# Six of eight hidden tiles transposed by the DMA queue from SBUF to SBUF instead of by TensorE, and one base for both roots

## The chip, the core and the metric

The kernel runs on one core of a Trainium2 chip. The metric is device microseconds (us) of one execution; lower is better. The engines that work here are TensorE (PE, with its weight loads PEld), VectorE (DVE), ScalarE (ACT), GpSimd (POOL) and the DMA queue that SyncE (SP) issues.

## What is computed

A gated feed-forward block (8 tiles of 128 tokens, 256 features, 1024 hidden units) with rounded activations and ternary weights behind a conditioned mixing of channels, added to its input:

```python
def _act_quant(x):
    scale = 127.0 / jnp.clip(jnp.max(jnp.abs(x), axis=-1, keepdims=True), 0.0001, None)
    return jnp.clip(jnp.round(x * scale), -128, 127) / scale
def _ternary_quant(w):
    s = jnp.mean(jnp.abs(w))
    return jnp.round(jnp.tanh(w / (s + EPS))) * jnp.arctanh(s)
def _linear_bit(x, w, g):        # _rmsnorm: g * x * rsqrt(mean(x*x) + EPS)
    return jnp.einsum('bsd,od->bso', _act_quant(_rmsnorm(x, g)), _ternary_quant(w))
c = jnp.einsum('bct,bcd->bdt', x, cond_weights[conditions])
h = jax.nn.silu(_linear_bit(c, w1, g1)) * _linear_bit(c, w2, g2)
out = x + _linear_bit(h, w3, g3)
```

## The kernel before

The program is written engine by engine, each with an order of its own and semaphores between them; an engine works its list strictly in order.

**Prologue.** The three weight matrices and x come in on SP's queue, the weights are turned into small integers and transposed on PE, x is mixed with the gathered condition weights, multiplied by its gains, rounded and transposed. POOL makes the arctanh of the three weight scales (`atanh`, L271) and from two of them the factors `x_deq` (L275), for which ACT's first `silu` waits.

**Hidden loop, one tile t of 128 tokens after the other.** PE multiplies into `a_ps` and `v_ps` (`up_a`, `up_v`, L713). ACT makes `gate` = silu(a) (`silu`, L392). DVE makes `hid` = v * gate (`hidden`, L539). ACT sums the squares of hid (`squares`, L399). POOL multiplies hid by the gains, `hg` (L319, tiles 0 to 6; DVE does tile 7 in `gain_last`, L584), and from the sum of squares makes two bases and their two powers, +1/2 and -1/2 (`h_roots`: `h_base` L303 and L305, `h_root` L310). DVE takes the largest magnitude of hg (`peak_of`, L548), makes the step and its reciprocal (`step_of` L554, `scale_of` L562). ACT rounds hg * scale by adding a large constant in float32 (`rounding`, L406; DVE does tile 7 in `rounding_last`, L590), so that the low half of each word of `hr` holds the rounded number as an fp16 pattern. PE transposes these halves into `t_ps` in eight blocks (`h_turn`, L746). DVE subtracts the offset and writes `hq_t` in bf16 (`keep_h`, L569). PE multiplies by the third weights into `y_ps` (`down`, L757). POOL makes the factor `h_deq0` (`h_deq_of`, L296), DVE scales y and adds x (`residual`, L576), SP stores (L191).

**Depth.** hid, hg, hr, hq_t, t_ps, y_ps and the small columns exist twice. POOL's list per tile is hg(t), two bases, roots, h_deq(t-1). DVE's list in round t is hid(t), peak(t-1), residual(t-3), step(t-1), keep_h(t-2), scale(t-1). PE's is up_a(t+1), down(t-3), up_v(t+1), h_turn(t-2). ACT's is silu(t+1), squares(t), rounding(t-1).

Of the kernel before, what the change touches and what calls it, by code (L numbers as in the profile page):

```python
# [34 lines left out]
def adaln_ffn(nc, x, cond, cond_w, w1, g1, w2, g2, w3, g3, out):  # L35
    ctx = ExitStack()
    with ctx:
# [60 lines left out]
        hr = sb("hr", [P, 2, HID])  # L98
        hq_t = sb("hq_t", [P, 2, KH, P], BF16)
        h_ss = sb("h_ss", [P, 2])  # L100
        h_base = sb("h_base", [P, 2, 2])
        h_root = sb("h_root", [P, 2, 2])
        h_peak = sb("h_peak", [P, 2])
        h_step = sb("h_step", [P, 2])
        h_scale = sb("h_scale", [P, 2])
        h_deq0 = sb("h_deq0", [P, 2])
# [38 lines left out]
        hr_ready, ht_ready, hq_ready, y_ready, out_ready = sem("hr_ready"), sem("ht_ready"), sem("hq_ready"), sem("y_ready"), sem("out_ready")  # L145
# [11 lines left out]
        def _(sp):  # L157
# [35 lines left out]

        @block.gpsimd
        def _(pool):
# [93 lines left out]
            def h_deq_of(t):  # L289

                b = slice(t % 2, t % 2 + 1)
                pool.wait_ge(hstep_ready, t + 1)
# [125 lines left out]
        def _(dve):  # L418
# [123 lines left out]
            def peak_of(t):  # L542
                b = slice(t % 2, t % 2 + 1)
# [4 lines left out]
                dve.tensor_reduce(h_peak[:, b], hg[:, t % 2], AX.X, ALU.max, apply_absolute_value=True).then_inc(hpeak_ready, 1)  # L548

            def step_of(t):  # L550
                b = slice(t % 2, t % 2 + 1)
# [4 lines left out]

            def scale_of(t):
                b = slice(t % 2, t % 2 + 1)
# [1 line left out]
                if t >= 2:  # L560
                    dve.wait_ge(hr_ready, t - 1)
                dve.reciprocal(h_scale[:, b], h_step[:, b]).then_inc(hscale_ready, 1)  # L562
# [238 lines left out]
```

## Time and profile before

| | |
|---|---|
| median of 3 runs (lowest, highest) | 76.11 us (76.05, 77.16) |
| the profiled execution | 76.79 us |
| its span (first to last instruction) | 75.1 us |
| busy: DVE, POOL, ACT, PE | 55.4, 51.6, 47.6, 46.1 us |
| mean granted clock of PE, share of full speed | 0.908 |

The span of a profile lies 1.7 us below the time of its own execution.
### The profile page before, as it was taken

What the parts mean: (1) busy time and instruction counts of PE and PEld (TensorE: products, weight loads), DVE (VectorE), ACT (ScalarE), POOL (GpSimd) and SP (SyncE); (2) the same over time, 40 slices, a digit from 0 to 9 for tenths busy, and PEclk for the clock granted to TensorE, in tenths of its full rate; (3) what the DMA queues carried; (4) which work ended last, traced back from release to release, by engine and by line L of the source; (5) the groups of instructions that cost most, each with busy time, mean ns of one, the idle gap of its engine ahead of it and who ended that gap; (6) DMA issues with size and microseconds to landing.
All of it is one profiled execution on the core that took longest, in us unless ns stands there. A gap on an engine that the chain in (4) does not pass through costs nothing.

```text
span 75.1 us, 1062 instructions
## 1 busy us (share of the span) xinstructions
PE 46.1 (61%) x298; PEld 29.8 (40%) x302; DVE 55.4 (74%) x116; ACT 47.6 (63%) x70; POOL 51.6 (69%) x94
## 2 busy tenths in 40 slices
PE   0200507993777154997985398977888462069950
PEld 0200407772457042382621154543535241068730
DVE  0202368469999999958678989979797989996450
ACT  5105417499979985993958959896979874320000
POOL 6878686354548888840889898989999998820100
PEclk9999999999999975559999999999999999755599
DMA  0599999965820000000000000100202020020212
GB/s 0 98 385 346 343 256 280 261 264 150 255 87 0 0 0 4 0 9 0 4 0 0 0 0 4 43 27 13 66 0 70 0 70 0 0 70 0 70 43 97
DMA packets 5369, 6.22 MB, mean 83 GB/s; under 512 B 500, under 2 KB 4980, under 8 KB 5364
## 3 DMA queue, kind: packets, MB, share of 16 engines
q1 hardware_dynamic: 5108, 6.03, 25.6%
q0 software_dynamic: 256, 0.13, 1.0%
q8 instruction: 2, 0.03, 0.2%
q14 instruction: 3, 0.02, 0.1%
HBM read 5.11 MB, written 1.05 MB: 82 GB/s over the span
## 4 chain that ended last, share of the span: by engine, by line
issue 23%; DVE 23%; POOL 22%; DMA 12%; PE 11%; ACT 4%; SPq 0%; POOLq 0%; DVEq 0%
DMA w_sb<-in_L_ffn_w 12%; POOL hg L319 11%; DVE xg L466 6%; PE y_ps L757 6%; DVE x_peak L471 5%; DVE cw_diag L439 3%; PE a_ps L640 3%; PE t_ps L746 3%; POOL h_deq L296 2%; DVE hid L539 2%; ACT hr L406 2%; DVE abs_sum L431 2%; POOL h_root L310 2%; POOL h_base L305 2%; POOL h_base L303 2%
## 5 line engine op out<-in xcount | busy, mean ns | idle before, releaser
L319 POOL TENSOR_TENSOR hg<-hid,g_all 128x1024 f32<-128x1024 f32 x7 | 16.5, 2356 | 3.1 <-DVE hid L539 3.1
L406 ACT ACTIVATE hr<-hg,rounder,h_scale 128x1024 f32<-128x1024 f32 x7 | 8.7, 1242 | 5.7 <-DVE h_scale L562 5.7
L548 DVE TENSOR_REDUCE h_peak<-hg 128x1 f32<-128x1024 f32 x8 | 9.7, 1217 | 2.1 <-POOL hg L319 2.1
L757 PE MATMUL y_ps<-w_t,hq_t 128*128 128x256 bf16 x64 | 9.9, 311 | 2.1 <-DVE hq_t L569 2.0
L713 PE MATMUL v_ps<-w_t,xq_t 128*128 128x512 bf16 x30 | 8.9, 414 | 3.4 <-DVE hid L539 3.4
L539 DVE SCALAR_TENSOR_TENSOR hid<-v_ps,x_deq,gate 128x1024 f32<-128x1024 f32 x8 | 10.2, 1270 | 0.9 <-PE v_ps L713 0.6
L392 ACT ACTIVATE gate<-a_ps,x_deq 128x1024 f32<-128x1024 f32 x8 | 8.8, 1099 | 2.2 <-PE a_ps L713 2.1
L713 PE MATMUL a_ps<-w_t,xq_t 128*128 128x512 bf16 x30 | 8.6, 405 | 1.5 <-issue 1.0
L218 POOL DMA_INDIRECT cw_rows<-in_L_cond_weights,row_idx x8 | 7.9, 982 | 2.4 <-issue 2.1
L757 PEld LDWEIGHTS y_ps<-w_t,hq_t 128*128 128x128 bf16 x64 | 6.7, 113 | 5.4 <-DVE hq_t L569 4.1
L399 ACT ACTIVATE h_sq_junk<-hid 128x1024 bf16<-128x1024 f32 x8 | 8.4, 1046 | 0.0
L746 PE MATMUL t_ps<-ident,hr 128*128 128x128 f16 x64 | 5.8, 243 | 4.2 <-ACT hr L406 4.2
L335 ACT ACTIVATE abs_values<-w_sb 128x1024 bf16<-128x1024 f32 x4 | 4.2, 1062 | 5.3 <-DMA w_sb<-in_L_ffn_w 5.3
L340 ACT ACTIVATE w_int<-w_sb,inv_mean 128x2048 int16<-128x2048 f32 x3 | 6.0, 1997 | 2.1 <-DVE inv_mean L448 2.1
L746 PEld LDWEIGHTS t_ps<-ident,hr 128*128 128x128 f16 x64 | 4.8, 110 | 5.9 <-ACT hr L406 4.6
L655 PE MATMUL y_ps<-abs_sum,ones 128*128 128x1 f32 x12 | 2.5, 316 | 7.5 <-DVE abs_sum L431 7.2
L640 PE MATMUL a_ps<-x_sb,cw_diag 128*128 128x256 f32 x16 | 6.0, 530 | 1.7 <-DVE cw_diag L439 1.6
L431 DVE TENSOR_REDUCE abs_sum<-w_sb 128x1 f32<-128x1024 f32 x2 | 2.4, 1220 | 5.3 <-DMA w_sb<-in_L_ffn_w 5.3
L466 DVE TENSOR_TENSOR xg<-a_ps,g 128x512 f32<-128x512 f32 x8 | 5.1, 683 | 1.6 <-ACT x_sq_junk L345 1.6
L713 PEld LDWEIGHTS v_ps<-w_t,xq_t 128*128 128x128 bf16 x32 | 2.8, 104 | 8.2 <-DVE hid L539 5.4
L310 POOL TENSOR_TENSOR h_root<-h_base,roots 128x2 f32<-128x2 f32 x8 | 5.6, 702 | 0.7
L296 POOL TENSOR_SCALAR h_deq<-h_step,h_root,atanh 128x1 f32<-128x1 f32 x8 | 3.6, 454 | 3.5 <-DVE x_sb L576 3.5
(73 smaller groups left out, 91.1 us busy)
## 6 DMA issues: line engine op xcount, KB each, us to landing
w_sb<-in_L_ffn_w SPq DMA_DIRECT2D x6, 512.0 KB, 4.4
x_sb<-in_x SPq DMA_DIRECT2D x4, 256.0 KB, 3.2
out<-x_sb SPq DMA_DIRECT2D x8, 128.0 KB, 1.7
g_all<-in_L_ffn_g SPq DMA_DIRECT2D x1, 512.0 KB, 4.2
g<-in_L_ffn_g SPq DMA_DIRECT2D x2, 128.0 KB, 3.1
cw_rows<-in_L_cond_weights,row_idx POOLq DMA_INDIRECT x8, 4.2
cond_i<-in_itok_B SPq DMA_DIRECT2D x1, 0.1 KB
```

Of the source, the lines that this page charges most:

```text
L218: pool.indirect_dma_start(cw_rows[:, t, :], None, cond_rows, bass.IndirectOffsetOnAxis(ap=row_idx[:, t:t + 1].bitcast(UINT32), axis=0)).th ...
L319: pool.tensor_tensor(hg[:, b], hid[:, b], g3_all[:], ALU.mult).then_inc(hg_ready, 1)
L392: act.activation(gate[:, t % 2], a_ps[:], ACT.Silu, scale=x_deq[:, 0, t // 2, t % 2:t % 2 + 1]).then_inc(gate_ready, 1)
L399: act.activation(h_sq_junk[:, t % 2], hid[:, t % 2], ACT.Square, accum_out=h_ss[:, t % 2:t % 2 + 1]).then_inc(hss_ready, 1)
L406: act.activation(hr[:, t % 2], hg[:, t % 2], ACT.Identity, scale=h_scale[:, t % 2:t % 2 + 1], bias=rounder[:]).then_inc(hr_ready, 1)
L466: dve.tensor_tensor(xg[:, p, k], xc_ps[p % 2], g12[:, k, :].unsqueeze(1).to_broadcast([P, 2, FEAT]), ALU.mult).then_inc(xg_ready, 1)
L539: dve.scalar_tensor_tensor(hid[:, t % 2], v_ps[:], x_deq[:, 1, t // 2, t % 2:t % 2 + 1], gate[:, t % 2], ALU.mult, ALU.mult).then_inc(hid_ ...
L548: dve.tensor_reduce(h_peak[:, b], hg[:, t % 2], AX.X, ALU.max, apply_absolute_value=True).then_inc(hpeak_ready, 1)
L640: last = pe.matmul(xc_ps[p % 2][:, i, :], cw_diag[:, 2 * p + i, :], x_sb[:, 2 * p + i, :], start=True, stop=True)
L713: last = pe.matmul(ps[:, n * HALF:(n + 1) * HALF], xq_t[:, which, c, t * P:(t + 1) * P], w_t[which][:, c, n * HALF:(n + 1) * HALF], start= ...
L746: last = pe.transpose(t_ps[t % 2][:, j * P:(j + 1) * P], low_half(hr[:, t % 2, j * P:(j + 1) * P]), ident[:])
L757: last = pe.matmul(y_ps[t % 2][:, 0:FEAT], hq_t[:, t % 2, j, :], w_t[2][:, j, :], start=(j == 0), stop=(j == KH - 1))
```

## The change

Tiles 0 to 5 of `hr` are no longer transposed by PE. ACT now writes `hr` as int16 (the conversion rounds), SP issues a transposing DMA from `hr` to the new `hr_t` in SBUF (256 KB a tile), and DVE's `keep_h` converts `hr_t` to bf16 with a copy from SBUF instead of from PSUM. Tiles 6 and 7 still go over PE, as int16 patterns. `keep_h` of a tile moves one round later on DVE (t-3 instead of t-2), `residual` one round later too (t-4), `down` goes behind `up_v` on PE. The small columns (`h_ss`, `h_base`, `h_root`, `h_step`, `h_scale`, `h_deq0`) exist four times (`RING`) instead of twice. POOL makes one base per tile instead of two and raises it to both powers; the scale that the second base carried goes into `x_deq` and into a second arctanh instruction. Output stores share SP's list with the transposes.

```diff
+RING = 4
+BY_DMA = TILES - 2
-        hr = sb("hr", [P, 2, HID])
+        hr = sb("hr", [P, 2, HID], INT16)
+        hr_t = sb("hr_t", [P, 2, KH, P], INT16)
 @ sync
-            for t in range(TILES):
+            def turn(t):
+                sp.wait_ge(hr_ready, t + 1)
+                if t >= 2:
+                    sp.wait_ge(hq_ready, t - 1)
+                sp.dma_start_transpose(hr_t[:, t % 2], hr[:, t % 2]).then_inc(ht_in[t % 2], 16)
+            for t in range(BY_DMA):
+                turn(t)
+                if t >= 3:
+                    store(t - 3)
+            for t in range(BY_DMA - 3, TILES):
+                store(t)
 @ gpsimd, arctanh_end
-                pool.tensor_scalar(atanh[:], total, 0.5, 0.0, ALU.mult, ALU.add).then_inc(atanh_ready, 1)
-                pool.wait_ge(atanh_ready, 1)
+                pool.tensor_scalar(atanh[:, 0:2], total[:, 0:2], 0.5, 0.0, ALU.mult, ALU.add).then_inc(atanh_ready, 1)
+                pool.tensor_scalar(atanh[:, 2:3], total[:, 2:3], 0.5 * FLOOR_STEP, 0.0, ALU.mult, ALU.add).then_inc(atanh_ready, 1)
+                pool.wait_ge(atanh_ready, 2)
 @ gpsimd, h_roots
-                pool.tensor_scalar(h_base[:, b, 0:1], h_ss[:, b:b + 1], FLOOR_STEP ** 2 / HID, FLOOR_STEP ** 2 * EPS,
-                                   ALU.mult, ALU.add).then_inc(hbase_ready, 1)
-                pool.tensor_scalar(h_base[:, b, 1:2], h_ss[:, b:b + 1], 1.0 / HID, EPS,
+                pool.tensor_scalar(h_base[:, r:r + 1], h_ss[:, r:r + 1], FLOOR_STEP ** 2 / HID, EPS,
                                    ALU.mult, ALU.add).then_inc(hbase_ready, 1)
...
-                pool.tensor_tensor(h_root[:, b], h_base[:, b], roots[:, :, 0], ALU.pow).then_inc(hroot_ready, 1)
+                pool.tensor_tensor(h_root[:, r], h_base[:, r:r + 1].to_broadcast([P, 2]), roots[:, :, 0], ALU.pow).then_inc(hroot_ready, 1)
 @ scalar, rounding
-                    act.wait_ge(ht_ready, t - 1)
-                act.activation(hr[:, t % 2], hg[:, t % 2], ACT.Identity, scale=h_scale[:, t % 2:t % 2 + 1],
-                               bias=rounder[:]).then_inc(hr_ready, 1)
+                    act.wait_ge(ht_in[t % 2], 16 * (t // 2))
+                act.activation(hr[:, t % 2], hg[:, t % 2], ACT.Copy, scale=h_scale[:, r:r + 1]).then_inc(hr_ready, 1)
 @ vector, keep_h
-                dve.wait_ge(ht_ready, t + 1)
                 if t >= 2:
                     dve.wait_ge(y_ready, t - 1)
-                dve.tensor_scalar(hq_t[:, t % 2], t_ps[t % 2][:, :].rearrange("p (j n) -> p j n", j=KH), -OFFSET, None,
-                                  ALU.add).then_inc(hq_ready, 1)
+                if t < BY_DMA:
+                    dve.wait_ge(ht_in[t % 2], 16 * (t // 2 + 1))
+                    src = hr_t[:, t % 2]
+                else:
+                    dve.wait_ge(ht_ready, t - BY_DMA + 1)
+                    src = t_ps[t % 2][:, :].bitcast(INT16).rearrange("p (j n) -> p j n", j=KH)
+                dve.tensor_copy(hq_t[:, t % 2], src).then_inc(hq_ready, 1)
 @ tensor, the loop
                 if t + 1 < TILES:
                     up_a(t + 1)
-                if t >= 3:
-                    down(t - 3)
-                if t + 1 < TILES:
                     up_v(t + 1)
...
-                if t >= 2:
-                    h_turn(t - 2)
+                if t >= 3:
+                    down(t - 3)
```

Where this moves instructions. DVE in the loop, round 4 before: `hid` of tile 4, then peak, residual, step, `keep_h` of tile 2 from PSUM, scale, and the next `hid`.

```order
L539 SCALAR_TENSOR_TENSOR hid<-v_ps,x_deq,gate 128x1024 [waits hss_ready,hg_ready,v_ready,gate_ready]
L548 TENSOR_REDUCE h_peak<-hg 128x1 [waits hg_ready]
L576 SCALAR_TENSOR_TENSOR x_sb<-y_ps,h_deq,x_sb 128x256 [waits hdeq0_ready,y_ready]
L554 TENSOR_SCALAR h_step<-h_peak,h_root 128x1 [waits hroot_ready,hpeak_ready]
L569 TENSOR_SCALAR hq_t<-t_ps 128x1024 [waits y_ready,ht_ready]
L562 RECIPROCAL h_scale<-h_step 128x1 [waits hr_ready,hstep_ready]
```

The same round after the change (`ht1_in` counts the transposes that have landed in the second half of `hr_t`).

```order
L556 SCALAR_TENSOR_TENSOR hid<-v_ps,x_deq,gate 128x1024 [waits hss_ready,hg_ready,v_ready,gate_ready]
L565 TENSOR_REDUCE h_peak<-hg 128x1 [waits hg_ready]
L598 SCALAR_TENSOR_TENSOR x_sb<-y_ps,h_deq,x_sb 128x256 [waits hdeq0_ready,y_ready]
L571 TENSOR_SCALAR h_step<-h_peak,h_root 128x1 [waits hroot_ready,hpeak_ready]
L591 CAST hq_t<-hr_t 128x1024 [waits ht1_in]
L579 RECIPROCAL h_scale<-h_step 128x1 [waits hstep_ready]
```

The copy stands in the same place between step and scale, is of tile 1 instead of 2, and reads SBUF instead of PSUM; scale and the next `hid` stay behind it.

PE after the change, from the first `down` on (`y_ps`): tile 0's, then the two `up` products of tile 5, then tile 1's `down`.

```order
L738 MATMUL v_ps<-w_t,xq_t 128x512 [waits hid_ready]
L738 MATMUL v_ps<-w_t,xq_t 128x512 x3
L779 MATMUL y_ps<-w_t,hq_t 128x256 [waits xq_ready,hq_ready]
L779 MATMUL y_ps<-w_t,hq_t 128x256 x7
L738 MATMUL a_ps<-w_t,xq_t 128x512 [waits gate_ready]
L738 MATMUL a_ps<-w_t,xq_t 128x512 x3
L738 MATMUL v_ps<-w_t,xq_t 128x512 [waits hid_ready]
L738 MATMUL v_ps<-w_t,xq_t 128x512 x3
L779 MATMUL y_ps<-w_t,hq_t 128x256 [waits xq_ready,hq_ready]
```

The eight transposes per tile that stood here are gone, and a `down` that waits for `keep_h` holds up both `up` products of the next tile; before, it stood between them.

PE's end, after the change: `down` of tiles 3 and 4, the transposes of tile 6, `down` of tile 5, the transposes of tile 7, and the last two.

```order
L779 MATMUL y_ps<-w_t,hq_t 128x256 [waits out_ready,hq_ready]
L779 MATMUL y_ps<-w_t,hq_t 128x256 x7
L779 MATMUL y_ps<-w_t,hq_t 128x256 [waits out_ready,hq_ready]
L779 MATMUL y_ps<-w_t,hq_t 128x256 x7
L768 MATMUL t_ps<-ident,hr 128x128 [waits wq_ready,hr_ready]
L768 MATMUL t_ps<-ident,hr 128x128 x7
L779 MATMUL y_ps<-w_t,hq_t 128x256 [waits out_ready,hq_ready]
L779 MATMUL y_ps<-w_t,hq_t 128x256 x7
L768 MATMUL t_ps<-ident,hr 128x128 [waits wq_ready,hr_last]
```

Before, `down` of tile 4 ran before the transposes of tile 5, long ahead of the transposes of tile 6; now it stands directly in front of these.

## Rows read from the trace of the kernel before

**Rows 1.** The page, part 1: engine, busy us (share of the span), instructions

```profile
PE 46.1 (61%) x298; PEld 29.8 (40%) x302; DVE 55.4 (74%) x116; ACT 47.6 (63%) x70; POOL 51.6 (69%) x94
```

**Rows 2.** Busy by engine in one period; PEclk, DMA share, GB/s last

```profile
47.63:51.62 3.99, 3.52 (x26) 1.99 (x26) 3.58 (x8) 3.64 (x6) 3.74 (x6) 1.00 0.10 33
```

**Rows 3.** Timeline of POOL, tile 3: start us, duration us, engine, line, operation

```profile
47.63 2.36 POOL L319 TENSOR_TENSOR hg<-hid,g_all 128x1024 f32<-128x1024 f32 x1
50.07 0.19 POOL L303 TENSOR_SCALAR h_base<-h_ss 128x1 f32<-128x1 f32 x1
50.34 0.19 POOL L305 TENSOR_SCALAR h_base<-h_ss 128x1 f32<-128x1 f32 x1
50.62 0.70 POOL L310 TENSOR_TENSOR h_root<-h_base,roots 128x2 f32<-128x2 f32 x1
51.32 0.34 POOL L296 TENSOR_SCALAR h_deq<-h_step,h_root,atanh 128x1 f32<-128x1 f32 x1
```

**Rows 4.** Timeline of DVE in the same round and the start of the next

```profile
48.35 1.26 DVE L539 SCALAR_TENSOR_TENSOR hid<-v_ps,x_deq,gate 128x1024 f32<-128x1024 f32 x1
50.02 1.22 DVE L548 TENSOR_REDUCE h_peak<-hg 128x1 f32<-128x1024 f32 x1 [0.41 <-POOL hg L319]
...
51.67 0.68 DVE L569 TENSOR_SCALAR hq_t<-t_ps 128x1024 bf16<-128x1024 f16 x1
52.34 1.26 DVE L539 SCALAR_TENSOR_TENSOR hid<-v_ps,x_deq,gate 128x1024 f32<-128x1024 f32 x1
```

**Rows 5.** Timeline of POOL ahead of the hidden loop

```profile
32.11 0.20 POOL L271 TENSOR_SCALAR atanh<-lg 128x3 f32<-128x3 f32 x1
32.41 0.52 POOL L275 TENSOR_SCALAR x_deq<-x_deq,atanh 128x8 f32<-128x8 f32 x2
```

**Rows 6.** Groups by form: count, busy us, mean ns, idle before and its end

```profile
L406 ACT ACTIVATE hr<-hg,rounder,h_scale 128x1024 f32<-128x1024 f32 x7 | 8.7, 1242 | 5.7 <-DVE h_scale L562 5.7
L569 DVE TENSOR_SCALAR hq_t<-t_ps 128x1024 bf16<-128x1024 f16 x8 | 5.5, 682 | 0.6 <-PE t_ps L746 0.6
L590 DVE TENSOR_SCALAR hr<-hg,h_scale 128x1024 f32<-128x1024 f32 x1 | 0.8, 753 | 0.0
```

**Rows 7.** Line L491: ns min/median/max, first and last start; POOL beside it, and earlier

```profile
L491 DVE TENSOR_SCALAR xr<-xg,x_scale x4: 348/348/353, 30.6 to 31.3; 128x256 f32<-128x256 f32 x4
30.50 0.97 POOL L265 TENSOR_TENSOR lg<-lg,minus_one 128x3 f32<-128x3 f32 x1
24.33 0.85 POOL L257 TENSOR_TENSOR lg<-lg,minus_one 128x3 f32<-128x3 f32 x1
```

**Rows 8.** Timeline of POOL and DVE behind the last hg of POOL

```profile
63.29 1.26 POOL L296 TENSOR_SCALAR h_deq<-h_step,h_root,atanh 128x1 f32<-128x1 f32 x1
63.13 1.21 DVE L584 TENSOR_TENSOR hg<-hid,g_all 128x1024 f32<-128x1024 f32 x1
```

**Rows 9.** DMA by queue (packets, MB, share), and issues (KB, us to landing)

```profile
q1 hardware_dynamic: 5108, 6.03, 25.6%
x_sb<-in_x SPq DMA_DIRECT2D x4, 256.0 KB, 3.2
out<-x_sb SPq DMA_DIRECT2D x8, 128.0 KB, 1.7
```

**Rows 10.** Timeline of PE at the end, then busy time and clock there

```profile
60.39 1.05 PE L757 MATMUL y_ps<-w_t,hq_t 128*128 128x256 bf16 x8 [1.25 <-DVE hq_t L569]
61.74 0.62 PE L746 MATMUL t_ps<-ident,hr 128*128 128x128 f16 x8 [0.30 <-ACT hr L406]
67.09 1.92 PE L757 MATMUL y_ps<-w_t,hq_t 128*128 128x256 bf16 x8
64.50:65.00 0.50, 0.00 (x0) 0.00 (x0) 0.50 (x3) 0.04 (x1) 0.34 (x3) 0.59 0.00 0
71.00:72.00 1.00, 1.00 (x9) 0.82 (x8) 0.41 (x1) 0.00 (x0) 0.00 (x0) 0.79 0.00 0
```

More of the change, by code:

```diff
@@ L97, in adaln_ffn @@
         hg = sb("hg", [P, 2, HID])
-        hr = sb("hr", [P, 2, HID])
+        hr = sb("hr", [P, 2, HID], INT16)
+        hr_t = sb("hr_t", [P, 2, KH, P], INT16)
         hq_t = sb("hq_t", [P, 2, KH, P], BF16)
[L100 to L106, printed above, removed]
+        h_ss = sb("h_ss", [P, RING])
+        h_base = sb("h_base", [P, RING])
+        h_root = sb("h_root", [P, RING, 2])
+        h_peak = sb("h_peak", [P, RING])
+        h_step = sb("h_step", [P, RING])
+        h_scale = sb("h_scale", [P, RING])
+        h_deq0 = sb("h_deq0", [P, RING])
         a_ps = ctx.enter_context(nc.psum_tensor("a_ps", [P, HID], FP32))
@@ L144, in adaln_ffn @@
         hpeak_ready, hstep_ready, hscale_ready, hdeq0_ready = sem("hpeak_ready"), sem("hstep_ready"), sem("hscale_ready"), sem("hdeq0_ready")
-        hr_ready, ht_ready, hq_ready, y_ready, out_ready = sem("hr_ready"), sem("ht_ready"), sem("hq_ready"), sem("y_ready"), sem("out_ready")
+        hr_ready, ht_in, ht_ready, hq_ready, y_ready, out_ready = sem("hr_ready"), [sem(f"ht{i}_in") for i in range(2)], sem("ht_ready"), sem("hq_ready"), sem("y_ready"), sem("out_ready")
         block = ctx.enter_context(nc.Block())
@@ L188, in _, with store @@
             sp.dma_start(g3_all[:], g3.partition_broadcast(P)).then_inc(g3_in, 16)
-            for t in range(TILES):
+            def turn(t):
[3 more added lines that the diff above has]
+                sp.dma_start_transpose(hr_t[:, t % 2], hr[:, t % 2]).then_inc(ht_in[t % 2], 16)
+            def store(t):
                 sp.wait_ge(out_ready, t + 1)
                 sp.dma_start(out_rows[:, t, :], x_sb[:, t, :]).then_inc(stored, 16)
+            for t in range(BY_DMA):
[4 more added lines that the diff above has]
+                store(t)
             sp.wait_ge(stored, 16 * TILES)
@@ L555, in step_of @@
                                   ALU.mult, ALU.max).then_inc(hstep_ready, 1)
             def scale_of(t):
[L558 removed]
+                r = t % RING
                 dve.wait_ge(hstep_ready, t + 1)
[L560 to L562 removed]
+                if t >= RING:
+                    dve.wait_ge(hr_ready, t - RING + 1)
+                dve.reciprocal(h_scale[:, r:r + 1], h_step[:, r:r + 1]).then_inc(hscale_ready, 1)
@@ L603, in _ @@
                 peak_of(t - 1)
+                if t >= 4:
+                    residual(t - 4)
+                step_of(t - 1)
                 if t >= 3:
-                    residual(t - 3)
-                step_of(t - 1)
-                keep_h(t - 2)
+                    keep_h(t - 3)
                 scale_of(t - 1)
@@ L614, in _ @@
             step_of(last - 1)
-            residual(last - 3)
+            residual(last - 4)
             scale_of(last - 1)
-            keep_h(last - 2)
+            keep_h(last - 3)
             peak_of(last)
             step_of(last)
+            keep_h(last - 2)
             scale_of(last)
             rounding_last(last)
+            residual(last - 3)
             keep_h(last - 1)
@@ L740, in h_turn @@
                     pe.wait_ge(hr_last, 1)
-                if t >= 2:
-                    pe.wait_ge(hq_ready, t - 1)
-                else:
-                    pe.wait_ge(wq_ready, 3 + t)
+                pe.wait_ge(wq_ready, 3 + t % 2)
                 for j in range(KH):
-                    last = pe.transpose(t_ps[t % 2][:, j * P:(j + 1) * P], low_half(hr[:, t % 2, j * P:(j + 1) * P]), ident[:])
+                    last = pe.transpose(t_ps[t % 2][:, j * P:(j + 1) * P], hr[:, t % 2, j * P:(j + 1) * P].bitcast(FP16), ident[:])
                 last.then_inc(ht_ready, 1)
```

44 lines of the change are left out of this document (24 added, 20 removed).

## The prediction

> **What bounds the kernel now.** I read the busy shares first, then one period of the hidden loop engine by engine, then the end. By the page DVE is the busiest engine [rows 1], but that is an average over the prologue, too. In one period of the loop POOL is the one without a hole: its five instructions follow each other from hg at 47.63 to the next hg at 51.62 [rows 2, 3], 3.99 us a tile: 2.36 for hg and 1.63 for two bases, roots and h_deq with the gaps between them. DVE sits idle 0.41 us in the same round, ahead of the peak, until POOL's hg ends [rows 4]; PE is busy 3.52 of 3.99 us at full clock, ACT 3.64 [rows 2]. So between the starts of hg(0) and hg(6) lie six POOL periods. Behind hg(6) a chain without POOL ends the program: peak, tile 7's hg on DVE, step, scale, rounding, PE's transposes and `down`, residual, store. PE does part of it at 1.2 GHz: its last work in the loop ends at 61.74 + 0.62 = 62.36, in the idle stretch behind it the granted clock falls (a mean of 0.59 from 64.5 to 65), and it comes back only after 71 [rows 10].
>
> **The change, part by part.**
>
> *One base less.* The second base starts 0.27 us behind the first (50.07, 50.34), and roots follow 0.28 behind [rows 3]. One of them goes: a period of 3.72 us where POOL stays the bound, and six periods make -1.62 us. DVE has room for it: without its 0.41 us of waiting its round is 3.58.
>
> *A second arctanh instruction* stands ahead of x_deq, for which the first gate waits. Two small dependent ones start 0.30 apart [rows 5], two without a wait 0.27 [rows 3]. I take +0.27; the lower bound is 0, if something else held the first hg.
>
> *Transposes off PE.* Six times 0.62 us [rows 10] are removed, worth nothing by themselves, since PE waits for DVE and POOL in the loop. Their work moves to SP's list, which has otherwise only loads that are long done and stores. `turn(t)` waits for hr(t) and for keep(t-2); on DVE keep(t-2) stands ahead of scale(t), so this second wait is always over. A store stands behind a transpose, never far ahead of one.
>
> *Landing of a transpose.* It is issued when the rounding ends, about 1.24 + 0.2 us behind scale(t) [rows 6], and is wanted by keep(t), two periods later and 0.55 us ahead of scale(t+2): 7.44 - 1.44 - 0.55 = 5.4 us of room. No row shows such a DMA. Nearest is the load of the same 256 KB, 3.2 us; a store of half the bytes takes 1.7. From the packets: 25.6% of 16 engines over 75.1 us, by 5108, is 60 ns a packet [rows 9]; 1024 source runs of 256 bytes over 16 engines would take 3.9 us, but 8192 pieces of 32 bytes, 31 us. I take 3.2 to 4.7 us, hidden by the room; beyond 5.4 see the rivals.
>
> *The conversion from SBUF.* `keep_h` costs 0.68 from PSUM. From SBUF to SBUF, DVE does 256 float32 in 0.348 us and 1024 in 0.753 [rows 6, 7]: 0.53 ns an element and 0.21 fixed, half of a plain pass such as L584's 1.21 for the same 1024 [rows 8]. With elements of half the size and the same gain again it is 0.21 + 0.27 = 0.48 us; bounds 0.35 and 0.75. On DVE alone that is a little less work than today.
>
> *What it meets.* Today `keep_h` starts at 51.67, just behind the start of hg at 51.62, runs wholly inside it, and both have their normal durations [rows 2, 4]: a copy from PSUM and POOL don't disturb each other. A copy from SBUF is another matter. In the tail, h_deq on POOL (0.34 as a rule) took 1.26 us: it began at 63.29, inside DVE's hg(7), whose two inputs lie in SBUF, and ended 0.21 behind that one's end at 64.34 [rows 3, 8]. So some DVE instructions on SBUF and POOL exclude each other, and there the later comer waited for the whole of the earlier. Now the order in the loop: POOL's next hg begins 1.36 us behind the end of the last one (1.63 - 0.27), keep 1.68 behind it (51.67 - 49.99). Keep is the later comer by 0.3 us, against an instruction of 2.36. For keep(0), which has no residual ahead of it, the two are about even.
>
> Do they exclude each other here, and who waits? Against it: four of L491's SBUF instructions kept 0.348 beside POOL's power of three numbers, and that one took 0.97 instead of 0.85 [rows 7]; a short POOL instruction did not hold DVE. No row has a long POOL instruction first. I take it that keep waits, because h_deq shows a wait to the end of the earlier one, and hg streams from SBUF all the time, where the power touches it briefly.
>
> The Trainium skill says it outright (SBUF — State Buffer, Who interferes with whom): copies and casts of DVE that use two ports share a port pair with GpSimd, whoever starts first holds it for the whole instruction, and the other blocks. The h_deq row agrees; L491's four do not show a wait. By the rule the sum is the one below, without it that of the first rival.
>
> *The price of keep waiting.* Behind it on DVE stand scale and the next hid; for that hid waits the next hg. From the end of hg: keep 0.4 until the next instruction, scale 0.07, hid 1.3, hg 2.36 and some gaps: 4.2 us a period, against 3.99. This holds for hg(4), hg(5), hg(6): +0.6. The first three periods keep their gain: -0.81. Keep(3) then waits for the end of hg(6), and hid(7), which today runs inside hg(6), comes behind both: 0.5 + 1.3 = +1.8 ahead of peak(6). Next PE: its last product ends about 0.5 us ahead of hg's start, and `down(0)` in front of both `up` products waits for keep(0): 0.5 + 2.36 + 0.5 = 3.4 us idle. In the idle stretch at the end the clock fell, from 62.36 on, before 65 was over [rows 10]; I expect the same here. PE's work of one tile, 3.52 - 0.62 = 2.9 us [rows 2, 10], takes 2.9 x 1.92/1.05 = 5.3 at the low clock, 1.1 more than the period: +1.0 once.
>
> *The end.* `down(4)` now stands ahead of the transposes of tile 6, behind keep(4), which comes behind scale(6): keep 0.5 and `down` 1.05 to 1.92 [rows 10], where today the transposes wait 1.44 for the rounding: +0.2 to +1.0. But PE starts again nearly a microsecond sooner, and so the clock comes back sooner for the last `down`. I take +0.15, bounds -0.3 and +1.0. The rounding without the added constant is at most 0.1 shorter.
>
> *Sum.* -0.81 + 0.6 + 1.8 + 1.0 + 0.27 + 0.15 = +3.0: a span of 78.1 instead of 75.1. The profiled execution took 76.79, 0.68 above the median of the runs shown and inside their spread; I put the change on the median: 79.1 us. Without the clock's fall 78.1; with keep at 0.35 or 0.75 and the end's bounds 77.6 to 80.6.
>
> **Rivals.**
> 1. *No exclusion.* Copy and hg run side by side, and POOL's period is 3.72: -1.62 + 0.27 + 0.15 = -1.2, that is 74.9, bounds 74.2 (no arctanh cost, an earlier clock) and 75.8. For it: L491's four. It decides if keep's rows stay under 0.75 while hg stays 2.36.
> 2. *POOL waits instead of DVE.* Each of four hg (3 to 6) grows by keep's 0.48, the period goes to 4.20: -1.62 + 1.92 + 0.27 + 0.15 = +0.7, 76.8; with 0.35, 76.3. For it: both long POOL rows in [rows 7, 8]; against: there POOL came later or touched SBUF only at its ends.
> 3. *The transposes land later than 5.4 us.* Keep then waits for the DMA, and two tiles take the landing plus 2.0 us: at 8 us a period of 5.0, 1.3 too much for six tiles, some 83 with PE's clock; at 6.5 about 79; with 31 us far more. Against it: the 256 KB row.
>
> **Chances.** Keep waits 0.45, rival 1 0.22, rival 2 0.18, rival 3 0.15. Likeliest is 79.1, its own range 77.6 to 80.6. The range over the cases, 74.6 to 80.6, leaves out the lower half of rival 1 and the larger part of rival 3. About 2% (1.5 us) is what a measurement of this kernel can tell from no change. Faster by more needs under 74.6: half of rival 1, 0.12. Within 2%: the other half, nearly all of rival 2 and the foot of the first case, 0.32. Slower: 0.56.
>
> **What would show it.** Keep's row from SBUF: near 0.5 and alone in time with hg (rival 1), near 2 us and ending with hg (mine), or 0.5 with hg near 2.8 (rival 2). Starts of hg 3.72 apart at first and 4.2 later, with one wider gap at the clock's fall. The waits of the hq_t rows: for POOL's port nothing is named, for rival 3 it is the DMA of hr_t. PEclk under 9 in the middle of the loop. The transposes' time to landing beside 5.4. I am wrong above all if hg and the copy run side by side unchanged.

## The result: 78.56 us, and the profile after

The changed kernel takes 78.56 us (median of 10 runs, 77.48 to 79.64), the kernel before beside it 76.13 us. The ratio is 1.0225, 95% interval [1.0161, 1.029]; here and below it leaves out the runs that were over 1.5% longer than the fastest of their kernel, and so it is smaller than that of the two medians, 1.032. The interval excludes that nothing changed, but it reaches below the 2% that the prediction names as the limit for telling a change from none. The forecast was 79.1 us and a range of 74.6 to 80.6. The profiled execution of the changed kernel took 77.82 us with a span of 76.1, that of the kernel before 76.79 us with 75.1. The two spans are therefore only 1.0 us apart where the medians are 2.4 apart.

First the page of the changed kernel: its busy line, the granted clock over the span, the groups of the two instructions that now touch the moved transposes, and their DMA.

```profile
PE 43.1 (57%) x251; PEld 26.1 (34%) x254; DVE 58.9 (77%) x116; ACT 46.7 (61%) x70; POOL 50.2 (66%) x87
PEclk9999999999999995699999999857999559999999
L424 ACT ACTIVATE hr<-hg,h_scale 128x1024 int16<-128x1024 f32 x7 | 8.0, 1143 | 4.4 <-DVE h_scale L579 4.4
L591 DVE CAST hq_t<-hr_t 128x1024 bf16<-128x1024 int16 x6 | 7.9, 1312 | 0.0
hr_t<-hr SPq DMA_TRANSPOSE x6, 3.1
```

PE and POOL have less to do than in [rows 1], DVE has 3.5 us more, and the row to look at is L591: the six copies from SBUF cost 7.9 us, 1312 ns each, with no idle time ahead of them. No wait on a semaphore is shown, and still a copy that should be short is long. Their single rows tell why. This is the timeline of DVE, with five of the six copies:

```profile
46.48 2.46 DVE L591 CAST hq_t<-hr_t 128x1024 bf16<-128x1024 int16 x1
48.85 0.15 DVE L579 RECIPROCAL h_scale<-h_step 128x1 f32<-128x1 f32 x1
48.92 1.26 DVE L556 SCALAR_TENSOR_TENSOR hid<-v_ps,x_deq,gate 128x1024 f32<-128x1024 f32 x1
...
51.75 1.22 DVE L591 CAST hq_t<-hr_t 128x1024 bf16<-128x1024 int16 x1
...
56.55 2.16 DVE L591 CAST hq_t<-hr_t 128x1024 bf16<-128x1024 int16 x1
...
61.53 1.22 DVE L591 CAST hq_t<-hr_t 128x1024 bf16<-128x1024 int16 x1
...
63.31 1.28 DVE L556 SCALAR_TENSOR_TENSOR hid<-v_ps,x_deq,gate 128x1024 f32<-128x1024 f32 x1 [0.50 <-ACT gate L408]
...
67.36 0.41 DVE L591 CAST hq_t<-hr_t 128x1024 bf16<-128x1024 int16 x1
```

And this is POOL in the same execution:

```profile
39.11 2.35 POOL L335 TENSOR_TENSOR hg<-hid,g_all 128x1024 f32<-128x1024 f32 x1
42.70 2.35 POOL L335 TENSOR_TENSOR hg<-hid,g_all 128x1024 f32<-128x1024 f32 x1
...
46.31 2.34 POOL L335 TENSOR_TENSOR hg<-hid,g_all 128x1024 f32<-128x1024 f32 x1
48.61 0.37 POOL L321 TENSOR_SCALAR h_base<-h_ss 128x1 f32<-128x1 f32 x1
...
50.33 2.35 POOL L335 TENSOR_TENSOR hg<-hid,g_all 128x1024 f32<-128x1024 f32 x1 [0.22 <-DVE hid L556]
54.80 0.19 POOL L321 TENSOR_SCALAR h_base<-h_ss 128x1 f32<-128x1 f32 x1 [2.12 <-ACT h_sq_junk L416]
...
56.08 2.35 POOL L335 TENSOR_TENSOR hg<-hid,g_all 128x1024 f32<-128x1024 f32 x1
...
60.11 2.35 POOL L335 TENSOR_TENSOR hg<-hid,g_all 128x1024 f32<-128x1024 f32 x1 [0.22 <-DVE hid L556]
```

The rows are read as sums of start and duration. Copy 0 runs to 48.94, hg(3) to 48.65; copy 1 to 52.97, hg(4) to 52.68; copy 2 to 58.71, hg(5) to 58.43; copy 3 to 62.75, hg(6) to 62.46. Each copy ends 0.28 or 0.29 us behind the hg in which it started, whether it started 0.17 or 1.42 us into it. At 67.36, where POOL has no hg any more, the same copy takes 0.41. POOL's hg keeps its 2.35 us throughout, as in [rows 3].

The starts of hg tell the periods. Up to hg(3) they lie 3.41, 3.59 and 3.61 us apart, against 3.67, 3.98 and 3.99 before. From there on they are 4.02, 5.75 and 4.03. In the two of these that are regular POOL waits 0.22 us for DVE's hid, so POOL no longer sets the period. The wide one is on PE. These are its rows, and then the windows of the stretch (us, busy by engine as in [rows 2], granted clock third from the end):

```profile
44.95 1.04 PE L738 MATMUL v_ps<-w_t,xq_t 128*128 128x512 bf16 x4 [0.97 <-DVE hid L556]
48.99 1.89 PE L779 MATMUL y_ps<-w_t,hq_t 128*128 128x256 bf16 x8 [3.00 <-DVE hq_t L591]
50.67 1.85 PE L738 MATMUL a_ps<-w_t,xq_t 128*128 128x512 bf16 x4
...
58.77 1.55 PE L779 MATMUL y_ps<-w_t,hq_t 128*128 128x256 bf16 x8 [2.68 <-DVE hq_t L591]
...
67.82 1.05 PE L779 MATMUL y_ps<-w_t,hq_t 128*128 128x256 bf16 x8 [3.73 <-DVE hq_t L591]
```

```profile
49.00:50.00 1.00, 1.00 (x5) 0.72 (x6) 1.00 (x2) 0.96 (x1) 0.94 (x2) 0.50 0.00 0
50.00:52.00 2.00, 2.00 (x9) 0.96 (x7) 2.00 (x5) 0.18 (x1) 1.78 (x2) 0.50 0.31 61
```

PE waits 3.00 us for copy 0, its clock falls to 0.50, the lower of its two levels (1.2 GHz), and `down(0)` takes 1.89 and the product for gate(5) behind it 1.85. ACT therefore starts gate(5) late, and behind that gate on ACT stand the squares of tile 4. POOL's `h_base` of tile 4 waits 2.12 us for these, and hg(5) stands behind it. Behind a second wait of 2.68 us, for copy 2, the clock is low again, 0.58 from 59 to 60 and 0.50 from 60 to 62.

### The profile page after: what moved, and what is told of

Its sections match the earlier page's. It is cut to its first block, busy times and chain, and to the rows that moved or that the text cites. A ratio compares the mean times of both kernels' runs of the same rounds, so it can differ in the third digit from the quotient of the medians.

```text
span 76.1 us, 958 instructions
## 1 busy us (share of the span) xinstructions
PE 43.1 (57%) x251; PEld 26.1 (34%) x254; DVE 58.9 (77%) x116; ACT 46.7 (61%) x70; POOL 50.2 (66%) x87
## 3 DMA queue, kind: packets, MB, share of 16 engines
HBM read 5.11 MB, written 1.05 MB: 81 GB/s over the span
## 4 chain that ended last, share of the span: by engine, by line
DVE 35%; POOL 16%; PE 14%; issue 11%; DMA 11%; ACT 7%; SPq 0%; DVEq 0%; POOLq 0%; ACTq 0%
DMA w_sb<-in_L_ffn_w 11%; POOL hg L335 9%; DVE hq_t L591 7%; PE y_ps L779 7%; DVE xg L483 6%; DVE x_peak L488 5%; DVE h_peak L565 4%; PE a_ps L738 4%; ACT gate L408 3%; PE a_ps L665 3%; DVE cw_diag L456 3%; DVE hid L556 2%; DVE abs_sum L448 2%; DVE x_sb L598 2%; ACT h_sq_junk L416 1%
## 5 line engine op out<-in xcount | busy, mean ns | idle before, releaser
L738 PE MATMUL a_ps<-w_t,xq_t 128*128 128x512 bf16 x30 | 10.4, 471 | 3.1 <-ACT gate L408 1.7
L424 ACT ACTIVATE hr<-hg,h_scale 128x1024 int16<-128x1024 f32 x7 | 8.0, 1143 | 4.4 <-DVE h_scale L579 4.4
L591 DVE CAST hq_t<-hr_t 128x1024 bf16<-128x1024 int16 x6 | 7.9, 1312 | 0.0
L738 PEld LDWEIGHTS a_ps<-w_t,xq_t 128*128 128x128 bf16 x32 | 3.4, 115 | 6.8 <-ACT gate L408 2.3
L321 POOL TENSOR_SCALAR h_base<-h_ss 128x1 f32<-128x1 f32 x8 | 2.2, 280 | 4.8 <-ACT h_sq_junk L416 4.7
```

The lines of the kernel that those rows point to most:

```text
L424: act.activation(hr[:, t % 2], hg[:, t % 2], ACT.Copy, scale=h_scale[:, r:r + 1]).then_inc(hr_ready, 1)
L591: dve.tensor_copy(hq_t[:, t % 2], src).then_inc(hq_ready, 1)
L738: last = pe.matmul(ps[:, n * HALF:(n + 1) * HALF], xq_t[:, which, c, t * P:(t + 1) * P], w_t[which][:, c, n * HALF:(n + 1) * HALF], start= ...
```

## The experiments

Theory A: the copy from SBUF and hg exclude each other, and the copy waits. Theory B: the copy, or the DMA that feeds it, is slow in itself. All ratios below are against the kernel before on the same chip, as the 1.0225 of the change is. Where two ratios are subtracted, the difference is multiplied by 76.4 us, the mean of the medians of the kernel before. The diffs are shown in part, with cuts marked by dots.

**e1. The copy moved out of hg.** In DVE's rounds it stands ahead of the peak instead of behind the step:

```diff
                 hidden(t)
+                if t >= 3:
+                    keep_h(t - 3)
                 peak_of(t - 1)
                 ...
                 step_of(t - 1)
-                if t >= 3:
-                    keep_h(t - 3)
                 scale_of(t - 1)
```

> The changed kernel with one move on DVE: in rounds 3 to 6 the conversion keep_h(t-3) stands ahead of peak(t-1) instead of behind step(t-1). Theory A (the conversion from SBUF and POOL's hg exclude each other, the later comer waits to the end of the earlier): keep now begins while hg(t-1) is still running or just done, and waits only for an end for which the peak behind it waits anyway; it is done before the next hg starts. Its rows go from 1.2 to 2.5 us to 0.4 to 0.9, hg starts come 3.7 to 3.95 us apart, PE's clock does not fall in the loop, and the time goes to about 75.3 us (74.5 to 76). Theory B (the conversion waits for its transpose, or is slow by itself when it reads what a DMA has just written): keep comes about 2 us earlier after its transpose, so its rows do not get shorter, and the time stays at 78 to 80.

Measured: 74.76 us (74.39 to 74.84), ratio 0.9796 [0.9727, 0.9864]. Two copies of this kernel on DVE's timeline:

```profile
45.10 0.54 DVE L591 CAST hq_t<-hr_t 128x1024 bf16<-128x1024 int16 x1
...
52.47 0.72 DVE L591 CAST hq_t<-hr_t 128x1024 bf16<-128x1024 int16 x1
```

And the two hg on POOL in which they start:

```profile
43.00 2.36 POOL L335 TENSOR_TENSOR hg<-hid,g_all 128x1024 f32<-128x1024 f32 x1
...
50.55 2.35 POOL L335 TENSOR_TENSOR hg<-hid,g_all 128x1024 f32<-128x1024 f32 x1
```

The hg of tile 2 runs to 45.36, that of tile 4 to 52.90: the four copies in the loop now start in the last 0.26 to 0.57 us of an hg and still end 0.28 or 0.29 behind it. POOL's h_base right behind takes 0.36 or 0.37 instead of 0.19 and ends 0.04 to 0.06 us behind the copy, and the periods are 3.77 or 3.78 instead of 3.60. A place in the order, and nothing else, is worth 4 per cent between the changed kernel and this one.

**e2. An eighth of the copy.** Only 128 of the 1024 elements are copied for tiles 0 to 5, so their outputs leave out seven eighths of the hidden units. POOL fills `hq_t` with zeros in the prologue:

```diff
+            pool.memset(hq_t[:], 0.0).then_inc(hq_made, 1)
...
-                dve.tensor_copy(hq_t[:, t % 2], src).then_inc(hq_ready, 1)
+                if t < BY_DMA:
...
+                    dve.tensor_copy(hq_t[:, t % 2, 0], src[:, 0]).then_inc(hq_ready, 1)
```

> The changed kernel with the conversion of tiles 0 to 5 cut to an eighth (128 of 1024 elements a partition; the rest of hq_t is zeros from a POOL memset in the prologue, so these tiles' outputs leave seven eighths of the hidden units out). Theory A (keep waits for the end of hg): the rows of keep for tiles 0 and 2 still end with hg, 1.9 to 2.3 us long against 2.46 and 2.16, though the work is an eighth; the time falls by at most 0.3 us a tile, to 77 to 78. Theory B (slow by itself): the rows shrink towards 0.1 to 0.3 us, and the time goes to about 75.

Measured: 78.99 us (78.84 and 79.15), ratio 1.036 [1.0251, 1.047]. DVE, the copies of tiles 0, 1 and 4:

```profile
47.56 2.22 DVE L595 CAST hq_t<-hr_t 128x128 bf16<-128x128 int16 x1
...
52.59 0.98 DVE L595 CAST hq_t<-hr_t 128x128 bf16<-128x128 int16 x1
...
67.22 0.17 DVE L595 CAST hq_t<-hr_t 128x128 bf16<-128x128 int16 x1
```

Alone the eighth takes 0.17, inside hg up to 2.22; hg(3) of this kernel ends at 49.73, the copy at 49.78. An eighth of the work still ends with hg, so the copy's own duration is not the cause. The row of tile 2 is 1.32 us, not the 1.9 to 2.3 expected, because it started later in its hg; it ends 0.05 behind it, too. The time lies above the 77 to 78 expected. The intervals of hg hold one of 5.81, the clock's fall, as in the changed kernel; and hg(0) starts at 36.80 instead of 35.70 in this kernel, which has POOL's zeroing (1.83 us, at 13.80) in its prologue. So its time says little, and its rows decide.

**e3. The same conversion without the exclusion.** It stays in its place and reads the same `hr_t`, but as an addition whose second input is a tile of zeros in PSUM:

```diff
-                dve.tensor_copy(hq_t[:, t % 2], src).then_inc(hq_ready, 1)
+                if t < BY_DMA:
...
+                    zeros = t_ps[1][:, :].bitcast(INT16).rearrange("p (j n) -> p j n", j=KH)
+                    dve.tensor_tensor(hq_t[:, t % 2], src, zeros, ALU.add).then_inc(hq_ready, 1)
...
+            dve.memset(t_ps[1][:, :].bitcast(FP32), 0.0).then_inc(zero_made, 1)
```

> The changed kernel with the conversion of tiles 0 to 5 written as a sum of the same int16 tile in SBUF and a tile of zeros in PSUM (zeroed once on DVE ahead of hid(2)), order unchanged: the same data, but a form in which DVE has only one operand in SBUF. Theory A: no exclusion against POOL; keep lies inside hg with a fixed duration, 0.7 us (two elements a cycle, as copies from PSUM) or 1.25 (one), hg stays 2.36, and the period is POOL's 3.72 or, with 1.25, DVE's 4.1 to 4.2. No clock fall in the loop. Time 74.5 to 75.5 with 0.7, 76.5 to 77.5 with 1.25. Theory B (DMA or SBUF data late): keep's rows keep their 1.2 to 2.5 us, and the time its 78 to 80.

Measured: 74.86 us (74.2 to 75.57), ratio 0.9789 [0.9683, 0.9895]. Its line of DVE's groups, then the first of the six on DVE and the hg beside it on POOL:

```profile
L595 DVE TENSOR_TENSOR hq_t<-hr_t,t_ps 128x1024 bf16<-128x1024 int16 x6 | 4.1, 677 | 0.0
```

```profile
47.05 0.68 DVE L595 TENSOR_TENSOR hq_t<-hr_t,t_ps 128x1024 bf16<-128x1024 int16 x1
46.58 2.36 POOL L335 TENSOR_TENSOR hg<-hid,g_all 128x1024 f32<-128x1024 f32 x1
```

677 ns is more than the copy's 0.41 alone, but all six have it, the four inside an hg as well as the two behind POOL's last: the first runs from 47.05 to 47.73, inside an hg from 46.58 to 48.94, which keeps its 2.36. The periods are 3.59 to 3.61 from the second to the last, and no clock falls in the loop. The DMA's transposes are untouched here, so their landing is not the cause either. Theory B is out.

**e4. One base alone**, in the kernel before; PE still does the transposes.

```diff
-                pool.tensor_scalar(h_base[:, b, 0:1], h_ss[:, b:b + 1], FLOOR_STEP ** 2 / HID, FLOOR_STEP ** 2 * EPS, ...)
-                pool.tensor_scalar(h_base[:, b, 1:2], h_ss[:, b:b + 1], 1.0 / HID, EPS, ...)
+                pool.tensor_scalar(h_base[:, b:b + 1], h_ss[:, b:b + 1], FLOOR_STEP ** 2 / HID, EPS, ...)
...
```

> The kernel before with one part of the change alone: one base for both roots (with the second arctanh instruction and the scale in x_deq), everything else as before. If POOL bounds the loop as read from the rows of before: hg starts 3.72 instead of 3.99 apart, six times 0.27 less, +0.1 to 0.27 for the arctanh: 74.6 to 75.0 us. If DVE's round (3.58 busy) or ACT limits it first, the periods stay over 3.85 and the time over 75.4.

Measured: 74.45 us (73.79 to 75.11), ratio 0.9735 [0.9627, 0.9843]. Its periods are 3.59 to 3.61 from the second on, shorter than the 3.72 expected, and the time lies below the 74.6 to 75.0. One base is worth 2.0 us here (1.2 to 2.9 by the interval).

**e5. The moved transposes alone**, with two bases and the arctanh in one instruction, as before:

```diff
-                pool.tensor_scalar(h_base[:, r:r + 1], h_ss[:, r:r + 1], FLOOR_STEP ** 2 / HID, EPS, ...)
+                pool.tensor_scalar(h_base[:, r, 0:1], h_ss[:, r:r + 1], FLOOR_STEP ** 2 / HID, FLOOR_STEP ** 2 * EPS, ...)
+                pool.tensor_scalar(h_base[:, r, 1:2], h_ss[:, r:r + 1], 1.0 / HID, EPS, ...)
...
```

> The changed kernel with the two bases of the kernel before: the moved transposes alone. With a base more POOL's hg starts 1.6 us behind the end of the last hg instead of 1.26; the copy of tile 0 stood 1.43 behind it, so it now comes first. Theory A (copy and hg exclude each other, and once the copy waits DVE sets the period): the copy of tile 0 stays near 0.4 us and hg(3) starts about 0.2 late; the copies of tiles 1 and 2, which have a residual ahead of them, come a little behind hg's start, wait to its end and give periods of 4.0 to 4.1. The three first periods lose 0.35 us each, one of two falls of the clock in the loop goes: 78.9 us, bounds 78.0 to 79.8. Rival (a base is worth its 0.39 us a tile wherever the copy is): six periods dearer, 80.9.

Measured: 79.35 us (78.96 to 80.22), ratio 1.0373 [1.0283, 1.0462]. This kernel shows both orders next to each other. POOL, hg of tiles 3 and 4:

```profile
47.61 2.56 POOL L336 TENSOR_TENSOR hg<-hid,g_all 128x1024 f32<-128x1024 f32 x1
...
51.80 2.35 POOL L336 TENSOR_TENSOR hg<-hid,g_all 128x1024 f32<-128x1024 f32 x1
```

DVE, copies of tiles 0 and 1:

```profile
47.55 0.42 DVE L592 CAST hq_t<-hr_t 128x1024 bf16<-128x1024 int16 x1
...
51.85 2.58 DVE L592 CAST hq_t<-hr_t 128x1024 bf16<-128x1024 int16 x1
```

Copy 0 starts 0.06 us ahead of hg(3): it keeps its 0.42, and hg takes 2.56 instead of 2.35. Copy 1 starts 0.05 us behind hg(4): now it waits, 2.58 in all. A tenth of a microsecond in the order decides between a price of 0.2 on POOL and one of 2.2 on DVE. The periods show less of it: hg(4) starts 4.19 us behind hg(3), and hg(5) 4.04 behind hg(4), where the period ahead of both is 3.98. The time lies in the expected range, but two falls of the clock stayed in the loop (0.51 from 48 to 49, 0.50 from 55 to 58), where I had expected one of two to go; only the second made a wide interval, 5.77.

The rival by which a base is worth the same wherever the copy is (80.9) is out. Alone the base brought 2.0 us, on top of the moved transposes (1.0373 - 1.0225) x 76.4 = 1.1. The intervals of these two runs alone would allow 2.0 as well; the rows decide. With two bases the first three periods are 3.68, 3.97 and 3.98 instead of 3.41, 3.59 and 3.61, 1.0 us more in all, and the last three 4.19, 4.04 and 5.77 instead of 4.02, 5.75 and 4.03, only 0.2 more: once the copy waits, DVE sets the period.

**e6. PE kept busy** while it waits: 28 transposes that nobody reads stand ahead of each `down` of tiles 0 to 4.

```diff
+FILL = 28
...
                 if t >= 3:
+                    if t == 3:
+                        pe.wait_ge(wq_ready, 4)
+                    for i in range(FILL):
+                        pe.transpose(t_ps[i % 2][:, 0:P], w_int[0][:, 0, 0:P].bitcast(FP16), ident[:])
                     down(t - 3)
```

> The changed kernel, with 28 PE transposes that nobody reads ahead of each down of tiles 0 to 4, in the idle stretches of PE; everything else as in the changed kernel. Theory A (hg start intervals of 5.75 come from PE's low clock after it idled 3 us): the copies still wait to the end of hg, intervals of hg stay near 4.02, but none is 5.75, the granted clock stays over 0.95 in the loop, and the time falls by 1.5 to 1.9 from 78.6: 76.8 us (76.3 to 77.2). Rival (the wide interval comes from the order of DVE, keep ahead of hid): the interval stays, 78.3 to 79.

Measured: 76.06 us (75.59 to 76.28), ratio 0.9951 [0.9874, 1.0028]. The clock line of its page, and hg(4) and hg(5) on POOL:

```profile
PEclk9999999999975895556999999999999999999999
```

```profile
50.83 2.36 POOL L336 TENSOR_TENSOR hg<-hid,g_all 128x1024 f32<-128x1024 f32 x1 [0.22 <-DVE hid L557]
...
54.96 2.36 POOL L336 TENSOR_TENSOR hg<-hid,g_all 128x1024 f32<-128x1024 f32 x1
```

The dips that remain lie in the first 19 of the 40 slices, that is before 35.4 of 74.5 us, ahead of hg(0) at 36.20. The copies wait as before, up to 2.46 us, but the interval of 5.75 is now 4.13. The gain against the changed kernel, (1.0225 - 0.9951) x 76.4 = 2.1 us, is more than the 1.5 to 1.9 that I expected, and the time lies below the expected 76.3 to 77.2. The two profiled spans, 76.1 and 74.5, differ by 1.6; where the rest of the gain comes from is not shown.

**e7, e10, e11, e8, e9. What the end is worth.** In PE's idle stretch ahead of the last transposes stand 14 matmuls that nobody reads; e7 and e10 are e4 with these, e11 is the kernel before with these. In the kernels the added lines stand in a helper, `fill(14)`; here they are written out.

```diff
+            pe.wait_ge(gate_ready, TILES)
+            for i in range(14):
+                pe.matmul(a_ps[:, 0:HALF], xq_t[:, 0, 0, 0:P], w_t[0][:, 0, 0:HALF], start=True, stop=True)
             h_turn(TILES - 2)
             down(TILES - 3)
```

e8 (22 of them) and e9 (15) are e1 and e3 with the same loop ahead of `down(4)`, which comes ahead of the transposes of tile 6 there.

> The kernel before with one base alone, and 14 matmuls of 512 columns that nobody reads on PE in its idle stretch of 3.4 us ahead of the transposes of tile 6. In the run without them the granted clock was 0.50 from 65 to 68, and down took 1.91 instead of 1.05. Theory (the clock at the end is worth about 1.2 us): clock 1.00 to the end, 73.2 us (72.8 to 73.8). Rival (DVE's copy and residuals set the end): 74.2 to 74.6 as without.

> The kernel before with the 14 idle matmuls at the end alone, two bases. Theory (PE's clock at the end is worth 1.2 to 1.8 us by itself, as beside one base): 74.7 us (74.2 to 75.3), and the base is worth the other 2.0. Rival (the fill pays only once POOL is faster): 75.8 to 76.6.

> The kernel before with one base and 14 idle matmuls at the end, once more beside the two others of this call: 72.7 us (72.3 to 73.0).

> The changed kernel with the copy moved ahead of the peak, and 22 matmuls that nobody reads on PE in its idle stretch of 5.5 us ahead of down of tile 4. Theory: down and the transposes at the end run at full clock (down 1.05 instead of 1.89), 73.6 us (73.0 to 74.2) against 74.8 without; what is left against the kernel with one base alone is the 0.2 us by which each copy delays a POOL period. Rival (the end is set by DVE): 74.6 to 74.9.

> The changed kernel with the zero tile in PSUM as the second input of the conversion (no exclusion), and 15 matmuls of 512 columns that nobody reads on PE ahead of down of tile 4. Both losses of the change are then gone and the six moved transposes remain. Theory (PE's transposes were covered by POOL, so moving them is worth nothing): the same as the kernel with one base and the same fill, 72.7 us (72.3 to 73.4). Rival (the moved transposes are worth their 0.62 us where PE waits at the end): 72.0 or less.

| kernel | us, median | ratio to before, 95% interval |
|---|---|---|
| e11, before with fill | 74.66 | 0.9812 [0.9752, 0.9871] |
| e7, one base with fill | 72.66 | 0.951 [0.944, 0.9581] |
| e10, the same again | 72.8 | 0.953 [0.947, 0.9589] |
| e8, changed, copy early, fill | 73.89 | 0.9666 [0.9592, 0.974] |
| e9, changed, zeros in PSUM, fill | 73.72 | 0.9662 [0.9602, 0.9723] |

The fill alone is worth 1.5 us (76.16 to 74.66 on that chip), and with one base the two runs at 72.7 and 72.8 us are the best here, e7 a little below the 72.8 to 73.8 expected. e8 lies 1.2 above e7; 0.7 of it are four periods of 3.77 instead of 3.60, the rest lies behind them. e9 has neither the exclusion nor the low clock at the end, and was expected to be as quick as e10, at 72.3 to 73.4 us; it took 73.72, 0.9 us more, and so the expectation failed. Both start hg(6) at the same time (57.39 and 57.41), so the difference lies behind it. DVE at the end of e9:

```profile
64.47 0.21 DVE L571 TENSOR_SCALAR h_step<-h_peak,h_root 128x1 f32<-128x1 f32 x1
64.60 0.68 DVE L595 TENSOR_TENSOR hq_t<-hr_t,t_ps 128x1024 bf16<-128x1024 int16 x1
...
66.05 0.48 DVE L604 SCALAR_TENSOR_TENSOR x_sb<-y_ps,h_deq,x_sb 128x256 f32<-128x256 f32 x1
66.45 0.68 DVE L597 CAST hq_t<-t_ps 128x1024 bf16<-128x1024 int16 x1
```

And of e10:

```profile
64.50 0.21 DVE L554 TENSOR_SCALAR h_step<-h_peak,h_root 128x1 f32<-128x1 f32 x1
64.75 0.17 DVE L562 RECIPROCAL h_scale<-h_step 128x1 f32<-128x1 f32 x1
64.95 0.75 DVE L590 TENSOR_SCALAR hr<-hg,h_scale 128x1024 f32<-128x1024 f32 x1
65.62 0.68 DVE L569 TENSOR_SCALAR hq_t<-t_ps 128x1024 bf16<-128x1024 f16 x1
```

Behind the last step (64.47 and 64.50) e9 has one more conversion and one more residual to do before it comes to tile 6's, at 66.45 instead of 65.62: 0.83 of the 0.9 us. The changed order does each conversion three rounds behind its tile instead of two, and so leaves one more for the end, where DVE works without a hole. The rival, a gain from the moved transposes (72.0 or less), is out: moving them, with the order that goes with it, is worth nothing in the loop and costs 0.8 at the end.

## Why the prediction was right, and where it was not

The forecast case is the one that came: the copy waits for hg. In microseconds, forecast and read from the two profiled executions:

| step | forecast | read |
|---|---|---|
| start of hg(0) | +0.27 | -0.29 (not the change's, see below) |
| first three periods | -0.81 | -1.03 |
| three blocked periods | +0.6 | about +0.1 |
| fall of the clock | +1.0 | +1.8 |
| behind hg(6): hid(7) late, the end | +1.8 + 0.15 | +0.5 |
| sum | +3.0 | +1.0 (medians: +2.4, ratio: +1.7) |

The mechanism was right, but that the time came within 0.6 us of the forecast is in part luck. The steps missed both ways: the first three periods gained 0.2 us more than forecast, the blocked ones cost 0.5 less, the fall of the clock cost 0.8 more, and behind hg(6) the profiled executions lost 1.5 less.

- *What it meets, and that keep waits*: right in the place (the later comer, 0.17 us behind hg(3)'s start, and 0.47 to 1.42 behind that of the next three, where I had 0.3) and in the end of the wait. The Trainium skill's rule (SBUF — State Buffer, Who interferes with whom: whoever starts first holds the shared ports for the whole instruction) agrees with the rows, 0.29 us from hg's end to the copy's. The same section says that a DVE instruction with one input in SBUF, outside the two-port modes, does not contend; e3's 677 ns inside hg agree. Why L491's four stayed at 348 ns beside POOL's power [rows 7] was not tried and stays open. A copy shows the same: the one at 67.36 keeps its 0.41 us though POOL's power `h_root`, from 66.99 to 67.80, came first, and that takes 0.81 instead of 0.71. So the wait for the whole instruction is shown for hg, not for every instruction of POOL.
- *Conversion from SBUF*: 0.41 us alone, forecast 0.48. *Landing*: 3.1 us (3.0 to 3.3), forecast 3.2 to 4.7, inside the 5.4 of room; rival 3 was never near. *Transposes off PE*: worth nothing in the loop, as forecast (e3 has e4's periods).
- *One base less*: the gain per period was 0.39, not 0.27. The periods are 3.60 where I had 3.72: the instruction's 0.27 went, and h_base starts 0.02 us ahead of hg's end as recorded where it stood 0.08 behind it [rows 3].
- *The second arctanh*: +0.27 on hg(0) was forecast, and this step failed; what came is the lower bound of 0 that the prediction names. The first gate is later, 1.24 us behind the start of atanh where it was 0.85. But hg(0) starts 3.86 to 3.88 us behind atanh in the three kernels with one arctanh instruction (before, e5, e11) and 3.88 or 3.89 in the ten with two. Something that no row names holds it there; the cause is open. The -0.29 of the table is a difference between executions: in e11, which has the prologue of the kernel before, hg(0) starts at 35.70 us as it does in the changed kernel, instead of 35.99.
- *Price of keep waiting*: the blocked period was mis-sized, 4.02 instead of 4.2. From hg's end it is 0.27 to the next hid, 1.26 for hid, 0.15 to hg, and 2.35 for hg; I had counted 0.47 for the first (0.4 and 0.07) and some gaps on top.
- *The clock falls once in the loop*: it fell twice, and the first fall cost 1.76 us in one interval, not 1.0. I had priced PE's own work at 1.92/1.05, but the way back to POOL is longer: gate(5) late on ACT, the squares of tile 4 behind it, h_base and hg(5) behind these. e6 bears this out: 5.75 without fill, 4.13 with it.
- *The end*: two terms were mis-sized, and one was missing. hid(7) starts 3.20 us behind hg(6) where it stood 0.71 behind, +2.5 instead of +1.8; of this DVE's wait of 0.50 us for gate(7), behind the second fall of the clock, is a part. In this execution the clock stayed at full speed at the end although PE had waited 3.73 us, so `down` took 1.05 where it had taken 1.92 [rows 10]. From hid(7) to the end of the span it is 12.79 us instead of 14.78, -2.0 where I had +0.15, and so the two spans differ by only 1.0; e11 shows what a full clock there is worth to the kernel before, 1.5 us. The part of the end that does not hang on the clock is DVE's, 0.8 us of one more conversion and residual (e9 against e10), which no step of mine named.
- Rival 1 (74.9) fell in the changed kernel. e3, which takes the exclusion away, measured 74.86, but that the two numbers agree is luck: its conversion takes 0.68 instead of 0.48, its periods are 3.60 instead of 3.72, and its end holds the 0.8 us just named. Rival 2, POOL waits, is the same exclusion with the other comer first: e5's hg of 2.56.

## What to carry to other kernels

Before an operand is moved from PSUM to SBUF, ask which other engine streams SBUF at that moment in the period, and whether the new instruction comes just ahead of it or just behind: here (e5) 0.05 us behind made the copy's row 2.2 us longer, and 0.06 ahead made hg's 0.2 longer. A copy that waits so shows no waited-for semaphore; it is found by its row ending with the other engine's row, and it can be cured by its place (e1) or by an input in PSUM (e3). And test each part of a change alone: here one part was worth 2.0 us (e4) and the other cost 2.9 (e5).

## What the runs showed of the hardware that I had not expected

- The wait does not depend on the waiter's size: 128 elements, 0.17 us alone, took up to 2.22 us (e2); 1024 elements, 0.41 alone, up to 2.58 (e5).
- An addition with one int16 input in SBUF and one in PSUM runs beside hg undisturbed at 0.68 us for 1024 elements, so it is a cheaper neighbour than a copy that takes 0.41 alone.
- PE's idle stretches have a price: filling them with work that nobody reads gave 2.1 us back to the changed kernel (e6) and 1.5 to the kernel before (e11).
- The length of an idle stretch alone does not decide whether the clock falls. After one of 3.00 us the clock was at 0.50; after one of 3.73 at the end of the same execution it stayed at 1.00. And the same product, `up_v` of tile 3, came behind the same wait once at full clock and once at half, first in e3, then in e9:

```profile
42.95 1.04 PE L746 MATMUL v_ps<-w_t,xq_t 128*128 128x512 bf16 x4 [2.01 <-DVE hid L556]
42.96 1.85 PE L746 MATMUL v_ps<-w_t,xq_t 128*128 128x512 bf16 x4 [2.02 <-DVE hid L556]
```

What tells them apart stays open. In e9 this low clock (0.50 from 44 to 46 us) did not delay hg, whose periods there are 3.59, 3.59 and 3.61: in the loop a fall cost time only where POOL came to wait for what was late.
